# Softmax exponentials of a two-layer graph attention kernel: one wide activation, or sixteen with bias and accumulated sum

**Trace summary.** One profiled execution on the slowest core, in us unless ns is written; L12 is line 12 of the kernel. 1 busy time (PEld: TensorE's weight loads), 2 busy tenths in 40 slices (PEclk: granted clock), 3 DMA queues, 4 the chain that ended last, 5 costly groups with the idle time before them and its releaser, 6 DMA issues.

```text
span 1880.8 us, 53080 instructions
## 1 busy us (share of the span) xinstructions
PE 1827.0 (97%) x23568; PEld 1441.5 (77%) x23568; DVE 1312.7 (70%) x1679; ACT 785.1 (42%) x1289; POOL 262.6 (14%) x395
## 2 busy tenths in 40 slices
PE   5999999999999999999899999999999999999976
PEld 4777777777777777777677777777777777777764
DVE  3567766767766777766777667777667777667765
ACT  3444443444443444433444334444334444334422
POOL 0011111111111111111211111111111111111111
PEclk9999999999999999999999999999999999999988
DMA  7222221222221222221522112222112222122111
GB/s 169 57 58 58 63 57 41 64 63 58 63 54 45 63 63 58 63 52 41 130 57 63 52 47 63 63 57 63 51 48 63 63 57 59 52 50 63 41 35 35
DMA packets 109896, 112.81 MB, mean 60 GB/s; under 512 B 7040, under 2 KB 72576, under 8 KB 109696
## 3 DMA queue, kind: packets, MB, share of 16 engines
q1 hardware_dynamic: 109696, 109.65, 23.2%
HBM read 76.07 MB, written 33.55 MB: 58 GB/s over the span
## 4 chain that ended last, share of the span: by engine, by line
PE 95%; DVE 2%; DMA 1%; ACT 1%; SPq 1%; issue 0%; POOLq 0%; POOL 0%; DVEq 0%
PE acc L300 59%; PE acc L389 19%; PE att L337 6%; PE att L365 5%; PE att L325 5%; DVE probs L567 0%; DMA bias_out<-in_L_gnn_bproj 0%; DVE w_lo L620 0%; DVE stats L604 0%; DVE x_res L601 0%; ACT probsT L472 0%; DMA x_in<-in_x 0%; SPq L203 0%; PE att L399 0%; SPq L228 0%
## 5 line engine op out<-in xcount | busy, mean ns | idle before, releaser
L458 ACT ACTIVATE qkT<-acc,bias_qkv 128x512 f32<-128x512 f32 x256 | 176.0, 688 | 686.3 <-PE acc L300 676.3
L300 PE MATMUL acc<-xT_hi,w_hi 128*128 128x512 f32 x1024 | 429.7, 420 | 20.2 <-DVE w_lo L620 17.3
L300 PE MATMUL acc<-xT_hi,w_lo 128*128 128x512 f32 x1024 | 407.0, 397 | 0.0
L300 PE MATMUL acc<-xT_lo,w_hi 128*128 128x512 f32 x1024 | 405.8, 396 | 0.0
L601 DVE TENSOR_TENSOR x_res<-acc,x_res 128x512 f32<-128x512 f32 x128 | 88.2, 689 | 322.1 <-PE acc L389 322.1
L467 ACT ACTIVATE v_rows<-acc 64x256 f32<-64x256 f32 x512 | 193.1, 377 | 250.1 <-PE acc L300 241.6
L714 POOL TENSOR_TENSOR var_eps<-mean_var,epsilon 128x1 f32<-128x1 f32 x128 | 30.1, 235 | 1557.1 <-DVE mean_var L607 1557.1
L300 PEld LDWEIGHTS acc<-xT_hi,w_hi 128*128 128x128 f32 x1024 | 193.3, 189 | 67.7 <-issue 18.3
L300 PEld LDWEIGHTS acc<-xT_hi,w_lo 128*128 128x128 f32 x1024 | 193.3, 189 | 46.0
L300 PEld LDWEIGHTS acc<-xT_lo,w_hi 128*128 128x128 f32 x1024 | 193.6, 189 | 36.8 <-issue 0.2
L300 PE MATMUL acc<-w_hi,xT_hi 128*128 128x512 f32 x512 | 217.5, 425 | 0.0
(11 more groups left out here) (50 smaller groups left out, 2273.2 us busy)
## 6 DMA issues: line engine op xcount, KB each, us to landing
x_in<-in_x SPq DMA_DIRECT2D x64, 256.0 KB, 5.0
x_res<-in_x SPq DMA_DIRECT2D x64, 256.0 KB, 2.9
hidden<-x_res SPq DMA_DIRECT2D x64, 256.0 KB, 2.1
x_in<-hidden SPq DMA_DIRECT2D x64, 256.0 KB, 4.9
x_res<-hidden SPq DMA_DIRECT2D x64, 256.0 KB, 3.0
out<-x_res SPq DMA_DIRECT2D x64, 256.0 KB, 2.1
w_raw<-in_L_gnn_Wqkv SPq DMA_DIRECT2D x16, 256.0 KB, 5.0
qkT<-in_L_gnn_Wqkv SPq DMA_DIRECT2D x8, 256.0 KB, 8.7
```

Source lines behind the costliest of these rows:

```text
L300: last = nc.tensor.matmul(acc[:, lane, :], fixed, moving, start=(kt == 0 and i == 0), stop=(kt == KT - 1 and i == 2))
L458: nc.scalar.activation(qkT[:, par, u, :], acc[:, lane, :], ACT.Identity, bias=bias_qkv[:, layer, u:u + 1]).then_inc(unit_saved[lane], 1)
```

**Timings so far.**

- median of 3 runs: 1885.73 us (1885.42 to 1887.55)
- the profiled execution: its time, its span: 1882.72 us, 1880.8 us
- TensorE matmul busy: 1827.0 us, 97%
- VectorE busy: 1312.7 us, 70%
- ScalarE busy: 785.1 us, 42%
- mean granted TensorE clock: 0.993
- share of the chain that ended last: PE 95%, DVE 2%
- VectorE: maximum, subtraction, sum, each of 128x1024, x128: 1220, 1225, 1209 ns
- VectorE: product with `row_inv` 128x1024, reciprocal 128x16, x128: 1215, 253 ns
- ScalarE: `Exp` of 128x1024, x128: 1054 ns
- TensorE idle in front of the transposes until the mask was added: 16.3 us in 8 waits

**Reference program.**

```python
qkv = (x @ Wqkv + bqkv).reshape(b, n, 3, h, dh)
scores = jnp.einsum('bhnd,bhmd->bhnm', q, k) * scale
scores = jnp.where(mask[None, None], scores, jnp.finfo(scores.dtype).min)
attn = jax.nn.softmax(scores, axis=-1)
y = jnp.einsum('bhnm,bhmd->bhnd', attn, v)
...
return y @ Wproj + bproj
...
x = _layernorm(x + layer(x), axis=-1)     # twice
```

**Patch.**

`Exp` of one 128x1024 tile becomes sixteen, one for each head's 64 columns, each with a per-partition bias (minus the scaled row maximum) and an accumulated sum as a second output. VectorE's subtraction and sum go; a product of 128x16 takes the subtraction's place. ScalarE does five heads where the wide `Exp` stood, and eleven after `split_y`; VectorE waits for all sixteen after its own `split_y`.

```diff
-            def exponentials(n, p):
-                act.wait_ge(shifted_done, n + p + 1)
-                nc.scalar.activation(probs[:, p % 2, :], probs[:, p % 2, :], ACT.Exp,
-                                     scale=SCALE).then_inc(exp_done, 1)
+            def exponentials(n, p, heads):
+                act.wait_ge(shift_done, n + p + 1)
+                for h in heads:
+                    head = probs[:, p % 2, NODES * h:NODES * (h + 1)]
+                    last = nc.scalar.activation(head, head, ACT.Exp, bias=row_shift[:, p % 2, h:h + 1], scale=SCALE,
+                                                accum_out=row_sum[:, p % 2, h:h + 1])
+                if heads.stop == HEADS:
+                    last.then_inc(exp_done, 1)
...
                         split_y(n, p)
-                        exponentials(n, p)
+                        exponentials(n, p, range(HEADS))     # tail
...
-                    exponentials(n, p)
+                    exponentials(n, p, range(0, 5))
                     save(units[1], group, group_par, product_layer)
                     if before:
                         split_y(n, p)
+                    exponentials(n, p, range(5, HEADS))
...
-                nc.vector.tensor_tensor(heads, heads, by_head(row_max[:]), ALU.subtract).then_inc(shifted_done, 1)
+                nc.vector.tensor_scalar(row_shift[:, p % 2, :], row_max[:], -SCALE, None, ALU.mult).then_inc(shift_done, 1)
...
-                nc.vector.tensor_reduce(row_sum[:], heads, AX_X, ALU.add).then_inc(sum_done, 1)
-                dve.wait_ge(sum_done, n + p + 1)
-                nc.vector.reciprocal(row_inv[:], row_sum[:]).then_inc(inv_done, 1)
+                nc.vector.reciprocal(row_inv[:], row_sum[:, p % 2, :]).then_inc(inv_done, 1)
...
-                    if not tail(k, p):
-                        sum_probs(n, p)
                     if not (k == FIRST and p == 0):
                         split_y(n, p)
-                    if tail(k, p):
-                        sum_probs(n, p)
+                    invert_sums(n, p)
                     normalise_probs(n, p)
```

More of the change, by code:

```diff
@@ L76, in build @@
         row_max = sb("row_max", [P, HEADS])
-        row_sum = sb("row_sum", [P, HEADS])
+        row_shift = sb("row_shift", [P, 2, HEADS])
+        row_sum = sb("row_sum", [P, 2, HEADS])
         row_inv = sb("row_inv", [P, HEADS])
@@ L124, in build @@
         max_done = sem("max_done")
-        shifted_done = sem("shifted_done")
-        sum_done = sem("sum_done")
+        shift_done = sem("shift_done")
         inv_done = sem("inv_done")
@@ L574, in shift_scores, with invert_sums @@
                 dve.wait_ge(max_done, n + p + 1)
-                nc.vector.tensor_tensor(heads, heads, by_head(row_max[:]), ALU.subtract).then_inc(shifted_done, 1)
-            def sum_probs(n, p):
-                heads = probs[:, p % 2, :].rearrange("t (h m) -> t h m", h=HEADS)
+                nc.vector.tensor_scalar(row_shift[:, p % 2, :], row_max[:], -SCALE, None, ALU.mult).then_inc(shift_done, 1)
+            def invert_sums(n, p):
                 dve.wait_ge(exp_done, n + p + 1)
-                nc.vector.tensor_reduce(row_sum[:], heads, AX_X, ALU.add).then_inc(sum_done, 1)
-                dve.wait_ge(sum_done, n + p + 1)
-                nc.vector.reciprocal(row_inv[:], row_sum[:]).then_inc(inv_done, 1)
+                nc.vector.reciprocal(row_inv[:], row_sum[:, p % 2, :]).then_inc(inv_done, 1)
             def normalise_probs(n, p):
```

**Outcome.** The kernel now needs 5.4% more time.

The changed kernel takes 1988.28 us (median of 4 runs, 1986.24 to 1990.36), the kernel before 1886.64 us in the same session: a ratio of 1.054, 95% interval 1.0523 to 1.0557, or 101.6 us more. The profiled executions span 1987.5 and 1880.8 us, 106.7 us apart.

The account below looks back on a forecast made before the run. The prediction took TensorE to bound the kernel. It added 126 us for slot 3 and 7 us for the tail to 1886, making 2019, and took 2022 us, range 1950 to 2150.

Parts of the forecast that it names:

- TensorE is the bound, and VectorE's saving is worth nothing by itself: Whole kernel: TensorE has no idle between 1000 and 1750 us, so the 2.4 us of VectorE saved per pair gain nothing.
- One head costs 0.38 us of ScalarE: Each small activation with bias and sum: 0.38 us, between 0.31 and 0.45; sixteen take 6.1 us for 1.05 before.
- The heads of slot 3 end at 1139.0, the transposes slip by 4.2 us, 30 times: Slot 3: late heads put `xT_lo` at about 1143.2, delaying the transposes by about 4.2 us in 30 of 32 groups.
- the term of 126 us: Slot 3's share of the forecast: transposes about 4.2 us late in 30 of the 32 groups, 126 us.
- Slots 0 to 2 swallow the delay: Slots without `split_x`: VectorE done within half a microsecond of the projection's end, slack absorbing it; not at 0.45 us a head.
- The tail's five pairs wait one to two microseconds each, 7 us: Tail: heads follow `split_y` undivided, so five pairs wait one to two microseconds each, 7 us.
- The way in which it could have come out faster: Overlapping heads at most 0.1 us each, all sixteen ending by about 1135.5: 1880 us; faster by over 0.2% given 0.04.

**Why the prediction was right, and where its sizes were off.**

The main cause of the 101.6 us: sixteen activations of 64 columns end ScalarE's work so late in slot 3, the last of a group's four pairs, where the `x` of the next group but one is split as well, that VectorE's chain behind them, which ends in the mask addition that frees TensorE's banks, is late by 3.2 us, in 30 of 32 groups. With one wide exponential, the subtraction and the sum put back in slot 3 alone, the kernel took 1896.9 us; with them put back in slots 0 to 2 instead it took 1991.2.

**TensorE is the bound, and VectorE's saving is worth nothing by itself.** Right. VectorE's busy time fell by 279 us and the kernel became slower; the steps from mask to mask between slots 1, 2 and 3 stayed at 14.1 us with either form.

**One head costs 0.38 us of ScalarE.** Too much: it is 0.33 us. The price was 225 ns for 64 columns, 89 for the bias and some 66 for the sum, added up. The activation's row is in fact 338 ns, but the next instruction starts before it is over. With the bias alone the heads come 0.24 us apart, with the sum alone too, and with both 0.33: each costs 0.09 us, so that 0.15 us would be left for the exponential alone (worked out, not run). So the bias was priced rightly, the sum 0.03 us too low and the 64 columns 0.08 us too high, as the overlap was left out. The trace before shows that overlap: the wide exponential began at 1130.78, while the copy in front of it was running until 1130.89:

```profile
1129.86 1.03 ACT L472 ACTIVATE probsT<-att 128x1024 f32<-128x1024 f32 x1
```

The Trainium skill, "ScalarE: Activation LUTs", in "What ACT_TABLE_LOAD costs", gives an activation 186 ns plus 0.833 ns a column and about 93 ns more for a per-partition bias. The same section gives an overlap of about 93 ns between activations that follow one another. The trace agrees for the heads, with rows of 245 ns without the bias and 338 with it, and 0.24 us from head to head where no sum is read. It does not agree for all activations: the `v_rows` copies of 64x256 out of PSUM have rows of 377 ns and start 0.39 us apart, so they do not overlap at all, while the `xT_hi` copies have rows of 0.62 us and start 0.52 us apart.

**The heads of slot 3 end at 1139.0, the transposes slip by 4.2 us, 30 times.** The mechanism was right, the term of 126 us that came of it was the one mis-sized. The heads ended at 1138.2 instead of 1139.0, the four `xT_lo`, VectorE's part of splitting `x`, at 1142.2 instead of 1143.2. The step from slot 3 to slot 0 grew by 3.2 us, 96.7 us in all: of the 1.0 us that each group came out cheaper, 0.8 is sixteen times the 0.05 us by which a head was overpriced. That VectorE's chain up to the mask is what counts was shown by moving two statistics operations, 1.1 us of it, behind the mask: 40.9 us came back. The prediction saw only the transposes wait. TensorE in fact stops twice, first for 1.2 us in front of the products that read `xT_lo` and then for 1.5 to 2.0 us in front of the transposes; both stops have the one cause, and the later one sets the sum.

**Slots 0 to 2 swallow the delay.** Right, but with next to nothing to spare. With the wide form put back in these slots alone, the kernel stayed at 1991.2 us. Before, VectorE was done with its product 3.3 us ahead of the projection and waited for it; now it is done 0.02 us behind it, and the residual starts as early as ever. The end of a slot 2, first in the kernel before, then in the kernel after:

```profile
1124.44 0.69 DVE L601 TENSOR_TENSOR x_res<-acc,x_res 128x512 f32<-128x512 f32 x1 [3.36 <-PE acc L389]
```
```profile
1123.17 1.23 DVE L591 TENSOR_TENSOR probs<-probs,row_inv 128x1024 f32<-128x1024 f32 x1
1124.42 0.69 DVE L604 TENSOR_TENSOR x_res<-acc,x_res 128x512 f32<-128x512 f32 x1
```

The prediction had it within half a microsecond of the projection's end. At its 0.38 us a head the residual would have been 0.8 us late. The mask addition of that slot ended at 1127.32 and the transposes began at 1128.07, where 0.14 us lies between the two when TensorE waits, so some 0.6 us of slack were left (an estimate from these rows). By its own price the step was thus not safe; that heads turned out cheaper made it hold.

**The tail's five pairs wait one to two microseconds each, 7 us.** The tail took 7.1 us more. The chain of waits in the kernel after shows the heads there as a link of their own, between the copy `yT_hi` and the reciprocal, 5.3 us long:

```profile
1937.27 0.60 ACT yT_hi L488
1937.86 5.31 ACT probs L481 x32
1943.18 0.02 issue
1943.20 0.26 DVE row_inv L586
```

Without the sums the tail took 120.5 us instead of 125.6, against 118.5 before: there too the loss goes with the length of the heads. TensorE's granted clock in the tail was 0.86 instead of 0.90, and its matmuls were busy for 91.9 us instead of 90.2, so some 1.7 us of the 7.1 may be the clock's (an estimate); no run takes the two apart.

**The way in which it could have come out faster**, heads at 0.1 us each: they did overlap, but by 0.09 us of a row that is 0.34 us long. With neither bias nor sum a head would still be at 0.15 us by the reckoning above.

Together: 96.7 and 7.1 us, and 2.9 us at the start that nothing foretold, are the 106.7 us between the two spans; the medians lie 101.6 us apart. The prediction had 126 and 7, which sum to 2019; the 3 us more of its 2022 have no term. The cause of the 2.9 us stays open: in the traces of the five other kernels that were run the same stretch was 0.1 to 2.9 us longer than in the kernel before.

**What to carry to other kernels.**

Fusing a subtraction and a sum into an activation was no gain here, as it cut the activation into sixteen: 1.05 us of ScalarE became 5.3. Each piece pays its fixed time again, and the per-partition operand and the sum add 0.09 us to each, so count pieces first and columns second. Ask of the engine that gets the work not how full it is (42% here) but when the last piece ends in the fullest slot, and what is queued behind it on the other engines. One slot in four carried nearly the whole loss, 96.7 of 106.7 us. A hybrid, with the new form only where there is slack, took 1896.9 us: almost back to where it was, but not below it.

**What the runs showed of the hardware that was not expected.**

An accumulated sum on ScalarE is an instruction of its own, a row of 192 ns for each of the 2048 heads, of which half overlaps with its neighbours: 0.09 us from head to head.

In the changed kernel TensorE's granted clock fell three times between the first 40 us and the tail, where in the kernel before it never did. Each time it was just after the wait in a slot 0, of groups 15, 19 and 27, counted from 0. In groups 19 and 27 the step from that slot to the next took 15.1 us where 13.5 is usual, and in group 15, whose slots also take in new weights, 17.6 us instead of 16.0. In group 15 TensorE had waited 1.6 us for `xT_lo` and 3.7 us for the mask, in the other two 1.2 us and 2.0 us. The windows of group 19, at the wait and behind it (busy time of each engine, then the granted clock, DMA share and GB/s):

```profile
1202.00:1205.00 3.00, 1.02 (x6) 0.52 (x5) 2.45 (x5) 0.69 (x1) 1.59 (x3) 1.00 0.00 0
1205.00:1210.40 5.40, 5.40 (x30) 4.27 (x38) 1.71 (x3) 2.67 (x11) 0.38 (x1) 0.68 0.17 59
1210.40:1225.00 14.60, 14.60 (x244) 11.68 (x248) 6.73 (x10) 9.35 (x38) 2.00 (x3) 1.00 0.10 34
```

A granted clock of 0.68 over 5.4 us is a part of it at 1.2 GHz instead of 2.4, and cost 1.6 us. It happened after 3 of 30 such waits, some 5 us in all; why after these stays open, as other groups waited just as long (1.2 and 2.0 us in group 3) at the full clock.
